# Row-scan transposes as identity products in 64x64 tiles, image-sum loads on two other queues, and the second root ahead of the last early copies

### What is the reference?

```python
def spectral(x, W):                        # W: (32, 32, C, C)
    xf = jnp.fft.rfft2(x, axes=(1, 2))
    low = xf[:, :32, :32, :]
    out_low = jnp.einsum('bxyc,xycd->bxyd', low, W.astype(xf.dtype))
    ...                                    # zero-padded to the full spectrum
    return jnp.fft.irfft2(out_f, s=(h, w), axes=(1, 2))

def down(inputs, w, b):                    # scan over rows
    def step(carry, row):
        x = row + carry
        r = jax.nn.relu(conv_row(x) + b)   # 5 taps along the width
        return (r, r)
    ...

x = x + spectral(_gn(x), L0_conv_W)        # _gn: group norm, 16 groups
x = x + down(_gn(x), L1_conv_w, L1_conv_b)
```

### Which lines change?

It makes three edits. The two functions that transpose in the scan no longer use a transpose of a 64x128 block but two ordinary products of 64x64 blocks with the identity, each written to its own half of the PSUM partitions; 16 + 16 transposes of a row become 32 + 32 products. The 16 loads of O go from ScalarE's queue to SyncE's (8, ahead of the first input rows) and GpSimd's (8). ScalarE makes all copies of the early units, so VectorE forms the image sums without copies in between; the second square root stands before the last unit's copies instead of behind them.

```diff
+        def load_modes(eng, h):
+            for ri in range(2):
+                for i in range(BG):
+                    rows = 64 * h + 32 * ri
+                    src = O_dram[2 * (BG * h + i) + ri].rearrange("kx ky d -> ky kx d")
+                    eng.dma_start(O[rows:rows + 32, i].rearrange("p (kx d) -> p kx d", d=C), src).then_inc(o_in[h], 16)
...
+            load_modes(sp, 1)
             load_chunk(0)
             load_chunk(1)
...
+            pool.wait_ge(o_stored, 128)
+            load_modes(pool, 0)
...
-            for n in range(EARLY - 1):
+            for n in range(EARLY - 1 if EARLY > 2 else EARLY):
                 early_unit(n)
...
             def transpose_x1(n):
...
-                            for jh in range(2):
-                                rows = slice(64 * jh, 64 * jh + 64)
-                                v = x1[c % 4][rows, h, qh, g, 2 * held:2 * held + 2, :].rearrange("p b n -> p (b n)")
-                                last = nc.tensor.transpose(ps[2 + jh][:, at:at + 64], v, ident[rows, rows])
+                            for b2 in range(2):
+                                for jh in range(2):
+                                    rows = slice(64 * jh, 64 * jh + 64)
+                                    last = nc.tensor.matmul(ps[2 + jh][64 * b2:64 * b2 + 64, at:at + 64],
+                                                            x1[c % 4][rows, h, qh, g, 2 * held + b2, :],
+                                                            ident[rows, rows], start=True, stop=True)
                 last.then_inc(t_done, 1)
...
-                        for bank in range(2):
-                            half = bank ^ g
-                            rows = slice(64 * half, 64 * half + 64)
-                            last = nc.tensor.transpose(ps[6 + bank][:, to:to + 64], r[g][t % 2][rows, at:at + P],
-                                                       ident[rows, rows])
+                        for jh in range(2):
+                            for bank in range(2):
+                                half = bank ^ g
+                                rows = slice(64 * half, 64 * half + 64)
+                                last = nc.tensor.matmul(ps[6 + bank][64 * jh:64 * jh + 64, to:to + 64],
+                                                        r[g][t % 2][rows, at + 64 * jh:at + 64 * jh + 64],
+                                                        ident[rows, rows], start=True, stop=True)
                 last.then_inc(rt_first if g == 0 else rt_done, 1)
...
-            act.wait_ge(o_stored, 128)
-            for h in range(2):
-                for ri in range(2):
-                    for i in range(BG):
-                        rows = 64 * h + 32 * ri
-                        src = O_dram[2 * (BG * h + i) + ri].rearrange("kx ky d -> ky kx d")
-                        act.dma_start(O[rows:rows + 32, i].rearrange("p (kx d) -> p kx d", d=C), src).then_inc(o_in, 16)
-
...
-            for n in range(EARLY):
+            def copy_early_unit(n):
                 for k in range(8):
                     for x in range(2):
-                        if not (x == 1 and k % 2 == 1):
-                            copy_piece(n, k, x, 2 * ((8 * n + k) % 3) + x)
-
+                        copy_piece(n, k, x, 2 * ((8 * n + k) % 3) + x)
+
+            for n in range(EARLY - 1):
+                copy_early_unit(n)
             act.wait_ge(var_ready, 2)
             nc.scalar.activation(small[:, 9, :], small[:, 8, :], ACT.Sqrt).then_inc(root_done, 1)
+            copy_early_unit(EARLY - 1)
...
             sign_pairs(0)
             sign_pairs(1)
-            step = 0
-            for n in range(EARLY - 1):
-                for k in (1, 3, 5, 7):
-                    copy_piece(n, k)
...
+            for h in range(2):
+                dve.wait_ge(o_in[h], 16 * B)
+            for i in range(BG):
+                for step in range(4):
+                    ins = image_sums(i, step)
+                    if i == BG - 1 and step == 3:
+                        ins.then_inc(sums_ready, 1)
+                    else:
+                        link(ins)
             dve.wait_ge(sums_done, 3)
...
-            for k in (5, 7):
-                copy_piece(EARLY - 1, k)
             dve.wait_ge(root_done, 2)
```

More of the change, by code:

```diff
@@ L211, in conv_preact_pair @@
         mix_done, o_copied, o_stored = sem("mix_done"), sem("o_copied"), sem("o_stored")
-        o_in, lv_signed = sem("o_in"), sem("lv_signed")
+        o_in, lv_signed = [sem(f"o_in{h}") for h in range(2)], sem("lv_signed")
         lv_in = [sem(f"lv_in{s}") for s in range(2)]
-        v_done, v_copied_act, v_copied_dve = sem("v_done"), sem("v_copied_act"), sem("v_copied_dve")
+        v_done, v_copied = sem("v_done"), sem("v_copied")
         v_stored = [sem(f"v_stored{s}") for s in range(VSLOTS)]
@@ L252, in v_act, with v_last @@
         def v_act(n, k):
[L253 to L258, removed]
+            return 16 * n + 2 * k + 2
+        def v_last(n):
+            return 16 * n + 16
         FILLS = [0, 1, 2, 3] + [f % 3 for f in range(2 * EARLY - 4)] + [f % 2 for f in range(2 * (UNITS - EARLY))]
@@ L318, in store_row_spectra @@
                 for x in range(2):
-                    sp.wait_ge(v_copied_act, v_act(n, 7))
-                    sp.wait_ge(v_copied_dve, v_dve(n, 7))
+                    sp.wait_ge(v_copied, v_last(n))
                     dst = V_dram[VR // VCH * hb:VR // VCH * (hb + 1), :, 2 * pp + x].rearrange("n p m -> p n m")
@@ L507, in early_unit @@
                     if turn >= 3:
-                        m = divmod(turn - 3, 8)
-                        pe.wait_ge(v_copied_act, v_act(*m))
-                        wait(pe, v_copied_dve, v_dve(*m))
+                        pe.wait_ge(v_copied, v_act(*divmod(turn - 3, 8)))
                     row_idft(n, k, (2 * (turn % 3), 2 * (turn % 3) + 1))
-            for n in range(EARLY - 1):
+            for n in range(EARLY - 1 if EARLY > 2 else EARLY):
                 early_unit(n)
@@ L525, in _ @@
                 ins.then_inc(half_summed if h == 0 else sums_done, 1)
-            early_unit(EARLY - 1)
+            if EARLY > 2:
+                early_unit(EARLY - 1)
             idft_w = table("idft_w")
@@ L598, in transpose_r @@
                     if piece_at(t + 1) is not None:
-                        pe.wait_ge(v_copied_act, v_act(*piece_at(t + 1)))
+                        pe.wait_ge(v_copied, v_act(*piece_at(t + 1)))
                 else:
@@ L607, in transpose_r @@
                         to = 64 * (2 * (2 * g + held) + qh)
-                        for bank in range(2):
-                            half = bank ^ g
-                            rows = slice(64 * half, 64 * half + 64)
-                            last = nc.tensor.transpose(ps[6 + bank][:, to:to + 64], r[g][t % 2][rows, at:at + P],
-                                                       ident[rows, rows])
+                        for jh in range(2):
[5 more added lines that the diff above has]
+                                                        ident[rows, rows], start=True, stop=True)
                 last.then_inc(rt_first if g == 0 else rt_done, 1)
-            pe.wait_ge(v_copied_act, v_act(EARLY - 1, 7))
-            pe.wait_ge(v_copied_dve, v_dve(EARLY - 1, 7))
+            pe.wait_ge(v_copied, v_last(EARLY - 1))
             for n in range(Y_AHEAD):
@@ L676, in copy_piece @@
                 nc.scalar.activation(VS[v_slot(n, x)][:, :, 4 * k:4 * k + 4],
-                                     ps[bank][:, :].rearrange("p (d h) -> p h d", d=4), ACT.Copy).then_inc(v_copied_act, 1)
-            for n in range(EARLY):
+                                     ps[bank][:, :].rearrange("p (d h) -> p h d", d=4), ACT.Copy).then_inc(v_copied, 1)
+            def copy_early_unit(n):
                 for k in range(8):
                     for x in range(2):
-                        if not (x == 1 and k % 2 == 1):
-                            copy_piece(n, k, x, 2 * ((8 * n + k) % 3) + x)
+                        copy_piece(n, k, x, 2 * ((8 * n + k) % 3) + x)
+            for n in range(EARLY - 1):
+                copy_early_unit(n)
             act.wait_ge(var_ready, 2)
             nc.scalar.activation(small[:, 9, :], small[:, 8, :], ACT.Sqrt).then_inc(root_done, 1)
+            copy_early_unit(EARLY - 1)
             def relu(t, g):
```

### What did one profiled run look like?

The page is one execution under the profiler, slowest core; times in us unless marked ns, Lnnn a source line. Parts: engine busy times, 40 slices in busy tenths (PEclk is TensorE's granted clock), DMA queues, the critical chain, the costliest instruction groups (busy, mean ns, idle before and its releaser), DMA issues.

```text
span 3437.5 us, 104674 instructions
## 1 busy us (share of the span) xinstructions
PE 3225.1 (94%) x43798; PEld 1675.1 (49%) x43798; DVE 2497.2 (73%) x4717; ACT 2000.6 (58%) x3972; POOL 48.7 (1%) x92
## 2 busy tenths in 40 slices
PE   6999999953799999999999999999999999999998
PEld 2333333333455555555555555555555555555555
DVE  4666566612678877888887878778888788888887
ACT  5666666612366665666665666656666566666665
POOL 1000000000000000000000000000000000000000
PEclk9999999966799999999999999999999999999999
DMA  9999999838778878888888888898888988888886
GB/s 404 419 405 406 409 409 407 341 58 176 233 219 231 228 219 252 249 230 233 226 253 242 230 228 233 237 253 229 235 227 236 266 230 237 237 234 225 238 241 180
DMA packets 1209310, 897.42 MB, mean 261 GB/s; under 512 B 81936, under 2 KB 1165328, under 8 KB 1175952
## 3 DMA queue, kind: packets, MB, share of 16 engines
q1 hardware_dynamic: 1186832, 884.35, 83.9%
q10 hardware_dynamic: 18896, 2.62, 0.6%
q0 software_dynamic: 3120, 3.76, 0.4%
HBM read 584.43 MB, written 306.18 MB: 259 GB/s over the span
## 4 chain that ended last, share of the span: by engine, by line
PE 86%; DMA 8%; DVE 2%; issue 2%; ACTq 1%; SPq 1%; ACT 0%; DVEq 0%
PE ps L585 38%; PE ps L544 15%; PE ps L611 9%; PE ps L411 9%; DMA arena<-in_x_dram 7%; PE ps L564 7%; PE ps L434 2%; PE ps L498 2%; ACTq L670 1%; PE ps L422 1%; PE ps L484 1%; SPq L287 1%; DVE arena L854 0%; DMA modes_out<-arena 0%; DVE arena L850 0%
## 5 line engine op out<-in xcount | busy, mean ns | idle before, releaser
L585 PE MATMUL ps<-arena,conv_w 64*64 64x512 f32 x12288 | 1439.7, 591 | 9.3 <-issue 9.3
L694 ACT ACTIVATE arena<-ps,bias 128x512 f32<-128x512 f32 x1024 | 703.0, 688 | 935.2 <-PE ps L585 876.2
L933 DVE SCALAR_TENSOR_TENSOR arena<-ps,neg_bias,arena 128x512 f32<-128x512 f32 x1022 | 767.2, 751 | 467.1 <-PE ps L585 412.6
L585 PEld LDWEIGHTS ps<-arena,conv_w 64*64 64x64 f32 x12288 | 508.9, 133 | 603.9 <-issue 541.7
L945 DVE TENSOR_TENSOR arena<-ps,arena 128x512 f32<-128x512 f32 x1024 | 655.3, 682 | 15.4 <-PE ps L611 15.3
L544 PE MATMUL ps<-arena,tables 64*64 64x256 f32 x8192 | 568.2, 392 | 19.0 <-DVE arena L923 17.0
L648 ACT ACTIVATE arena<-arena 128x512 f32<-128x512 f32 x640 | 408.8, 645 | 248.0 <-DMA arena<-in_x_dram 248.0
L611 PEld LDWEIGHTS ps<-tables,arena 64*128 64x128 f32 x8192 | 336.8, 138 | 424.7 <-issue 424.5
L411 PE MATMUL ps<-arena,tables 128*64 128x512 f32 x2048 | 487.7, 615 | 54.1 <-DMA arena<-in_x_dram 53.9
L711 ACT ACTIVATE arena<-ps,norm 128x256 f32<-128x256 f32 x1024 | 492.4, 568 | 2.8 <-PE ps L564 2.8
L611 PE MATMUL ps<-tables,arena 64*128 64x64 f32 x8192 | 450.7, 229 | 7.5 <-issue 5.5
(11 more groups left out here) (68 smaller groups left out, 849.3 us busy)
## 6 DMA issues: line engine op xcount, KB each, us to landing
arena<-in_x_dram SPq DMA_DIRECT2D x256, 1024.0 KB, 16.1
arena<-in_x_dram SPq DMA_DIRECT2D x512, 512.0 KB, 6.6
out_dram<-arena SPq DMA_DIRECT2D x256, 512.0 KB, 6.3
out_dram<-arena SPq DMA_DIRECT2D x512, 256.0 KB, 4.0
row_spectra<-arena SPq DMA_DIRECT2D x16, 2048.0 KB, 13.2
arena<-row_spectra SPq DMA_DIRECT2D x64, 512.0 KB, 3.9
arena<-in_L_conv_W_dram SPq DMA_DIRECT2D x128, 32.0 KB, 2.0
arena<-modes_out SPq DMA_DIRECT2D x32, 128.0 KB, 8.8
```

The costliest lines, as they stand in the source:

```text
L585: last = nc.tensor.matmul(ps[4 + g][to:to + 64, :], conv[rows, m, :], moving(g, m)[rows], start=(m == 0), stop=(m == 2))
L694: nc.scalar.activation(r[g][t % 2], ps[4 + g][:, :], ACT.Relu, bias=bias[:, 0:1]).then_inc(r_done, 1)
L933: nc.vector.scalar_tensor_tensor(u[g][:, :, :, 1:P + 1], ps[4 + g][:, :].rearrange("p (a q j) -> p a q j", a=2, q=2), neg_bias[:, 0:1], gx ...
```

### How fast was the old version?

| | before |
|---|---|
| time, median of 3 runs | 3444.55 us (3437.83 to 3448.11) |
| profiled execution: time; span | 3439.27 us; 3437.5 us |
| TensorE busy | 3225.1 us (94%), 43798 matmuls |
| VectorE / ScalarE busy | 2497.2 us (73%) / 2000.6 us (58%) |
| chain that ended last | PE 86%, DMA 8%, DVE 2%, issue 2%; by line L585 38%, L544 15%, L611 9%, L564 7% |
| instruction queue q8 | 354 packets, 5.80 MB |
| 1500 to 3400 us of the span: PE, DVE, ACT busy | 1879.09, 1535.88, 1169.34 us of 1900 |
| the same stretch: granted clock, DMA share | 1.00, 0.85 |

### What did the forecast say?

The prediction took TensorE to bound the scan: 3444 + 333 (products) + 100 (instruction supply) - 25 (earlier start before the scan), about 3850 us, between 3700 and 4200; slower 0.94.

### What happened to the run time?

Change in run time: +29.6%.

| | before | after |
|---|---|---|
| time, median | 3446.33 us (3437.83 to 3452.47, 4 runs) | 4468.93 us (4465.53 to 4473.72, 4 runs) |
| ratio after / before | | 1.2962, 95% interval 1.2927 to 1.2997 |
| profiled execution: time; span | 3439.27; 3437.5 us | 4465.53; 4463.7 us |
| first convolution of the scan begins | 909.67 us | 900.04 us |
| average scan row (span end less that, over 512) | 4.94 us | 6.96 us |

The change made the kernel 30% slower, by some 1023 us. The first rows are from the page of the changed kernel: busy times, then the granted clock and the DMA share in 40 slices, the instruction queue, the chain that ended last, and one group of TensorE's products, with the time that the engine was idle before them (260.5 us, of which 257.8 "issue").

What follows compares the result with a forecast made beforehand.

Steps and rivals of the forecast that it cites:

- TensorE sets the pace of the scan, so what is added to it is added to the time: Scan: TensorE busy 1879.09 of 1900 us, VectorE and ScalarE have room; the added 333 us lie all on the path.
- 128 product instructions at 14 ns instead of 32 transposes, 0.65 us a row or 333 us: Scan rows: 128 64-column instructions take 1.8 us against 1.14 for the transposes, 333 us more over 512 rows.
- Instruction supply costs 0.2 us a row, 100 us: Scan: 1.31 packets a row need at least 4.9 us, under 5.4 of work; busy data queues may add 100 us.
- at 4.8 us a packet the kernel would take 4220 us: Scan: if instruction supply falls to 4.8 us a packet, a row takes 6.3 us and the kernel about 4220.
- 25 us earlier before the scan: Before the scan: without ScalarE's 41 us of issuing loads and copies among image sums, the stage ending at 888.72 ends earlier.
- The strongest way to the other side: pairs at 7.5 ns at the full clock: Scan products: 128 at 7.5 ns take 0.96 us, kernel about 3330 us; faster by over 0.3% given 0.04.

Runs made afterwards that it cites:

- the moves alone: Changed kernel with both transposing functions of the kernel before put back, load queues, ScalarE copies and earlier root kept: 3431.8 us, ratio 0.9983.

### Why was the prediction wrong?

The main cause of the outcome: in the changed scan TensorE runs out of instructions. They come over a DMA queue in packets of 256. A row went from 72 to 168 pairs of weight load and product, 1.33 packets; in the scan one packet came every 5.2 us, and the average row took 1.33 times that, 6.96 us, instead of 4.94, although a row in which TensorE did not have to pause took only 5.31. With seven eighths of the scan's input and output rows left out (51 instead of 169 GB/s) and TensorE's instructions the same, the kernel took 3835 instead of 4469 us. In the kernel before, 96 added pairs a row of one column each, which no result uses, brought the same pauses: rows of 6.14 us when undisturbed took 7.64 on average, part of that by a lower clock.

The prediction forecast slower and named this mechanism, but gave 3850 us with 4200 as the upper end; 4469 us were measured. Its steps in turn:

- **TensorE sets the pace of the scan, so what is added to it is added to the time.** Right: with the old transposes put back and the rest of the change kept, the kernel took 3432 us, ratio 0.9983 to before, so the whole loss came with the products.
- **128 product instructions at 14 ns instead of 32 transposes, 0.65 us a row or 333 us.** Right in size: the row without pauses grew from 4.74 to 5.31 us, 0.57 us a row or 292 us; the block of products took 1.97 us, 15 ns each. The reason was only half right. The 14 ns were worked out from columns, but added pairs of a single column took 14.8 ns too, so in these 64x64 tiles it was not the columns that set the time.
- **Instruction supply costs 0.2 us a row, 100 us.** This is the step that failed. The undisturbed row of 5.31 us became 6.96 on average, 1.65 us more, where the same difference was 0.20 before: some 1.4 us a row, over 700 us. The prediction took the interval of one packet from the stage in which TensorE mixes the modes, 3.74 us, found 4.9 us a row of supply under 5.4 us of work, and added a little for the busier data queues. The interval in the scan was 5.23 us. The packet's transfer was as long as in the mix (1.08 and 1.10 us); the time from the engine's entry into a packet to the start of the next one's transfer was 2.76 us instead of 1.38, and fell to 1.80 when most of the data traffic was taken away. The trace of the kernel before had this already. Counted at 256 instructions to a packet, the next transfer began there 3.7 us on average after the engine entered a packet of the scan (303 packets, DMA share 0.84); with 1.05 us of transfer and the 1.4 us from landing to resumption that is some 6.1 us a packet, an estimate, where TensorE's work used one in 8.2. The prediction had the right sentence, that at 4.8 us a packet the kernel would take 4220 us, but treated as an outer case what was the likely one, and 5.2 us lay outside even that.
- **The clock was not in the sum.** Mostly behind pauses, the granted clock fell to its lower level: its mean from 1500 to 3400 us was 0.96 where it had been 1.00, and the trace's clock records have 266 us of the scan at 1.2 GHz against 26 before. At most half of the 240 us more is lost time, 120 us; it is part of the 1.4 us a row above. In the run with less data traffic it was 1.00 again.
- **25 us earlier before the scan.** The right sign, too large: the scan's first convolution began 9.6 us earlier (900.04 instead of 909.67 us), and with the moves alone the kernel gained 6 us (0.2 to 3.3 in a thousand).
- **The strongest way to the other side: pairs at 7.5 ns at the full clock.** It did not come: a pair took 15 ns at the half clock with 32 columns, in the mix, 15 ns at the full clock with 64 columns and 14.8 ns with one.

What stays open: why a packet's start comes later under traffic. The share of busy DMA engines alone does not order the cases, 3.86 us a packet at 0.29 in the mix but 4.30 us at 0.17 in the scan with an eighth of its data; which engine carried each packet and what stood ahead of it there was not tried.

### What carries over to other kernels?

Count instructions, not only work: where a stage packs its products into short instructions, set instructions of a stage over 256 against the interval of instruction packets, and read that interval from the stretch with the data traffic that the new stage will have, not from a quiet one. A pause of TensorE that is put down to "issue", in the middle of products without any wait between them, with a packet of the instruction queue landing some 1.4 us before each resumption, is this limit. Against it less traffic helped here (pauses down from 13% to 4% of the chain), and so did fewer instructions: with products over 128 partitions, 104 pairs a row, the pauses went, though each of those instructions took so much longer that the kernel came to 4683 us. An average of supply just under the work is no margin: with half of the products, 120 pairs a row, supply at 5.2 us a packet would be 5.0 us under 5.5 of work, and the average row still took 5.9.

### What did the runs show of the hardware that was not expected?

- A pair of float32 weight load and product in rotating 64x64 tiles takes about 15 ns whether it has 64 columns or one (1.97 us for 128 pairs, 1.42 us for 96).
- An identity product written over 128 partitions from 64 rows took 56 ns for each of its two instructions, 112 in all, where the transpose of the same block took 31 and its four 64x64 instructions 60.
- Going back and forth between 64x64 products and 64x128 transposes costs time at each change: groups of 2 to 8 instructions then start 0.16 to 0.22 us apart at the full clock, and a row of 32 such groups took 14.14 us, part of it at the lower clock.
- The engine resumed about 1.4 us after the packet with its instructions had landed, in the mix as in the scan.
- The granted clock fell without any pause of TensorE in the run with that row: 0.70 from 1500 to 3400 us, with TensorE busy for all of the 1900 us.
